# Matmuls of zeros left out around and inside a quantised stage

### What is the reference?

```python
x = _layernorm(x + _L0_attn_ref(x, ...))                                 # attention, 16 heads
x = _layernorm(x + _L0_xattn_ref(x, fside_BxS2xS2_0, ctx_1024))          # quantised stage
x = _layernorm(x + _L0_ffn_ref(x, Wg, Wu, Wd, Wr, temperature))          # router and 8 experts

def _smooth_quant_linear(x, w):                  # called twice by the quantised stage
    amax_x = jnp.max(jnp.abs(x), axis=0)
    amax_w = jnp.max(jnp.abs(w), axis=0)
    s = jnp.maximum(jnp.sqrt(jnp.maximum(amax_x, EPS) / jnp.maximum(amax_w, EPS)), EPS)
    xs, ws = x / s, w * s
    x_scale = jnp.maximum(jnp.max(jnp.abs(xs), axis=-1, keepdims=True), EPS) / QMAX
    w_scale = jnp.maximum(jnp.max(jnp.abs(ws), axis=-1, keepdims=True), EPS) / QMAX
    x_q = jnp.clip(jnp.round(xs / x_scale), -QMAX, QMAX)
    w_q = jnp.clip(jnp.round(ws / w_scale), -QMAX, QMAX)
    return x_q @ w_q.T * x_scale * w_scale.T

h = _smooth_quant_linear(x, gate_up)             # 512 columns in, 512 out
gate, up = jnp.split(h, 2, axis=-1)
out = _smooth_quant_linear(silu(gate) * up, down)     # 256 columns in, 512 out
```

### What does the change do?

The matmuls of zeros behind the last projection of the attention (10), and all in the quantised stage (5 at its start; 8 behind the turning of the tokens and 16 or 6 behind the spreading of the factors, in each of the two linears; 24 at its end) are dropped, 77 on each core. The 10 at the kernel's start stay. Nothing else is changed.

```diff
@@ front_phase, tensor
                     else:
                         fold_output(n)
-            keep_busy(nc, g, score[0], 10)
@@ quant_phase, tensor
         def _(pe):
-            keep_busy(nc, g, g.bank[7], 5)
             for i, w, n, tiles in LINEARS:
...
                     last.then_inc(top_mm, 1)
-                keep_busy(nc, g, g.bank[7], 8)
 
                 pe.wait_ge(factor_ready, 2 * i + 1)
                 spread(nc, scale_bank, factor[:, 1], g.ident, n).then_inc(spread_mm, 1)
                 pe.wait_ge(factor_ready, 2 * i + 2)
                 spread(nc, inverse_bank, factor[:, 0], g.ident, n).then_inc(spread_mm, 1)
-                keep_busy(nc, g, g.bank[7], 16 if i == 0 else 6)
                 def turn_tokens(half):
...
                     last.then_inc(out_mm, 1)
-            keep_busy(nc, g, g.bank[7], 24)
```

### What did one profiled run look like?

The page is one execution under the profiler, slowest core; times in us unless marked ns, Lnnn a source line. Parts: engine busy times, 40 slices in busy tenths (PEclk is TensorE's granted clock), DMA queues, the critical chain, the costliest instruction groups (busy, mean ns, idle before and its releaser), DMA issues. The chain is left out here.

```text
span 458.0 us, 6773 instructions; the slowest of 8 cores (456.1 to 458.0 us)
## 1 busy us (share of the span) xinstructions
PE 432.7 (94%) x2443; PEld 370.3 (81%) x2443; DVE 256.0 (56%) x654; ACT 262.6 (57%) x589; POOL 229.9 (50%) x187
## 2 busy tenths in 40 slices
PE   8989999999999999899999987878999999999994
PEld 4868779888888888788888844437999999999993
DVE  4584455475654675655565588783834433434435
ACT  5577975756866756769577417753635535435201
POOL 0273644443453356434521005328999897999300
PEclk9888888888888889999999999998999999999999
DMA  7897110210301202102000039800148547551001
GB/s 213 250 310 231 58 46 17 59 64 1 99 24 31 73 17 59 47 1 57 1 0 2 0 47 317 281 1 1 62 151 248 166 140 247 155 156 59 1 0 48
DMA packets 21250, 42.87 MB, mean 94 GB/s; under 512 B 1888, under 2 KB 4320, under 8 KB 21216
## 3 DMA queue, kind: packets, MB, share of 16 engines
q1 hardware_dynamic: 21216, 42.43, 30.6%
HBM read 41.90 MB, written 0.52 MB: 93 GB/s over the span
## 5 line engine op out<-in xcount | busy, mean ns | idle before, releaser
L247 POOL TENSOR_TENSOR vo_w_low<-vo_w,vo_hi 128x640 fp32r<-128x640 f32 x16 | 25.1, 1569 | 79.3 <-ACT vo_hi L241 79.3
L760 ACT ACTIVATE probs<-probs,neg_max 128x256 f32<-128x256 f32 (+1 forms) x64 | 35.6, 557 | 24.1 <-DVE neg_max L856 23.9
L1545 ACT ACTIVATE silu<-bank 128x256 f32<-128x256 f32 x32 | 12.2, 380 | 63.1 <-PE bank L107 63.1
L1635 DVE TENSOR_TENSOR bank<-bank,silu 128x256 f32<-128x256 f32 x32 | 13.8, 432 | 56.8 <-ACT silu L1545 56.5
L1673 POOL TENSOR_TENSOR expert_down_low<-expert_down,expert_down_hi 128x512 fp32r<-128x512 f32 x32 | 41.6, 1309 | 2.7 <-ACT expert_down_hi L1524 2.6
L871 DVE TENSOR_TENSOR pt_lo<-bank,pt_hi 128x512 fp32r<-128x512 f32 (+1 forms) x64 | 28.4, 485 | 24.9 <-ACT pt_hi L775 24.8
L1673 POOL TENSOR_TENSOR expert_gate_low<-expert_gate,expert_gate_hi 128x512 fp32r<-128x512 f32 x28 | 36.6, 1306 | 8.4 <-ACT expert_gate_hi L1524 4.3
L1673 POOL TENSOR_TENSOR expert_up_low<-expert_up,expert_up_hi 128x512 fp32r<-128x512 f32 x28 | 36.6, 1307 | 0.0
L106 PE MATMUL bank<-xt_lo,expert_up_hi 128*128 128x256 f32 x128 | 36.2, 283 | 0.0
L105 PE MATMUL bank<-xt_hi,expert_up_hi 128*128 128x256 f32 x128 | 36.2, 283 | 0.0
L107 PE MATMUL bank<-xt_hi,expert_up_low 128*128 128x256 f32 x128 | 36.2, 283 | 0.0
(11 more groups left out here) (323 smaller groups left out, 1388.0 us busy)
## 6 DMA issues: line engine op xcount, KB each, us to landing
expert_gate<-in_w_g SPq DMA_DIRECT2D x8, 1024.0 KB, 7.9
expert_up<-in_w_u SPq DMA_DIRECT2D x8, 1024.0 KB, 10.7
expert_down<-in_w_d SPq DMA_DIRECT2D x8, 1024.0 KB, 7.1
vo_w<-in_vo_w SPq DMA_DIRECT2D x8, 640.0 KB, 4.6
qk_w<-in_qk_w SPq DMA_DIRECT2D x8, 512.0 KB, 4.2
rope_w<-in_rope_w SPq DMA_DIRECT2D x8, 192.0 KB, 3.3
x_t<-in_x_t SPq DMA_DIRECT2D x4, 256.0 KB, 5.5
wa<-in_w_a SPq DMA_DIRECT2D x4, 256.0 KB, 6.2
```

The lines of the kernel that those rows point to most:

```text
L247: nc.gpsimd.tensor_tensor(g.vo_lo[j // 2 % 2][:, j % 2], g.vo_w[j // 2 % 2][:, j % 2], g.vo_hi[:, j % 2].bitcast(F32), ALU.subtract).then_ ...
L760: last = nc.scalar.activation(row, row, ACT.Exp, scale=-1.0, bias=neg_max[:, j % 2, q:q + 1], accum_out=row_sum[:, j % 2, q:q + 1])
L1545: nc.scalar.activation(silu[:, f % 2, :], gate_up[f][:, 0:T], ACT.Silu).then_inc(silu_ready, 1)
L1635: nc.vector.tensor_tensor(h, gate_up[f][:, T:], silu[:, f % 2, :], ALU.mult).then_inc(h_ready, 1)
```

### How fast was the old version?

| what | before |
| --- | --- |
| time, median of 2 runs | 459.97 us (459.96 to 459.97) |
| the profiled execution's own time | 459.86 us |
| its span, slowest core (all cores) | 458.0 us (456.1 to 458.0) |
| mean granted TensorE clock of the cores | 0.926 to 0.931 |
| TensorE busy, share of the span | 432.7 us, 94% |
| VectorE, ScalarE, GpSimd busy | 56%, 57%, 50% |
| chain that ended last: TensorE's share | 31% |

### Did it help?

New time over old: 1.0106, so slower.

The changed kernel takes 464.89 us (median), the kernel before beside it 460.02 us: 4.9 us more, a ratio of 1.0106 with a 95% interval of 1.0094 to 1.0118. It is slower, inside 2%.

The account below looks back on a forecast made before the run. The prediction took the quantised stage as bound by a chain of small steps between TensorE, VectorE and ScalarE, the experts by TensorE. Losses of 4.5, 1.5 and 0.5 us summed to +6.5: 466.5 us, 8 in 10 between 462.0 and 470.5.

Parts of the forecast that it names:

- The zeros lie off the path and dropping them gives nothing back: Quantised stage: TensorE still idled behind each group of zeros (1.05, 0.99, 1.33 us), so dropping them returns almost nothing directly.
- The clock is at 1.2 GHz for most of the stage, and the first linear loses 4.5 us: Quantised stage without zeros: TensorE idles, then works in bursts taking up to twice as long; first linear 4.5 us.
- The token transposes: First linear: about 1.0 us lost of the transposes' 1.97, as VectorE paces the rest.
- the transposes of the factors: First linear, the spread of the factors: 1.0 us lost of 1.09.
- The weights' transposes: First linear: 1.2 us lost of 1.97.
- The product: First linear: 1.3 us lost of 3.63, as that dense stretch may bring the clock back.
- The second linear loses 1.5 us: Second linear of the quantised stage: about half the columns and fewer tiles, so 1.5 us lost, an estimate.
- The experts' transposes lose 0.5 us: Ahead of the experts' products: transposes of 1.06 us lose 0.5 us at the lower clock.
- The experts begin at the lower clock in both kernels, so nothing is added there: Experts' start: the lower clock stands there with and without the zeros, so no loss is added.

### Why was the prediction right in direction and 1.6 us too high?

The main cause is TensorE's clock: without the zeros it falls to 1.2 GHz (granted 0.50) at the start of the quantised stage, again in its second linear and again ahead of the experts, and bursts that other engines wait for take twice as long. 464.89 us were measured, 4.9 us more than before; 466.5 was predicted, with 462.0 to 470.5 as the range. That the work of the zeros, and not their place in the stream, holds the clock is shown by the kernel with all 77 zeros at 16 columns instead of 512: it loses 5.6 us against the kernel before (452.9 us, the mean of two, against 447.3).

Below, a time "from the stage's start" counts from VectorE's first norm step of the quantised stage, and a median is that of the eight cores of one launch. The slowest core lost 2.0 us up to the reading of the first product, 1.7 from there through the second linear, 0.5 at the experts' transposes and 0.8 behind them, where the prediction had 4.5, 1.5, 0.5 and nothing. Point by point:

- *The zeros lie off the path and dropping them gives nothing back.* Held. The stage began 268.45 us into the span on the slowest core after, 268.49 before, and TensorE's wait ahead of the token transposes grew from 1.05 to 4.51 us, while they began at 270.73 against 270.79.
- *The clock is at 1.2 GHz for most of the stage, and the first linear loses 4.5 us.* The clock went as forecast (granted 0.50 from 270 to 285 us and from 300 to 305 on the slowest core), but the loss failed in size: the first linear lost 2.0 us up to the reading of the first product (22.24 us from the stage's start against 20.25, median of the cores). The token transposes cost 1.2 us (1.0 predicted) and the transposes of the factors 0.6 (1.0 predicted). The weights' transposes were to cost 1.2 and cost nothing: from VectorE's rounding of the weights to its clamping of the turned ones it was 3.79 us against 3.90, as its maxima and roundings of the tokens ran beside them. The product was to cost 1.3 and took 3.63 us in both kernels on the slowest core, with 0.3 us more ahead of the reading of its first tile: the clock rose during the dense run of 28 transposes ahead of it (0.80 in the 5 us from 285 us, 1.00 in the next 5).
- *The second linear loses 1.5 us.* About right: the median core lost 1.3 us, 1.1 of it from the second linear's maxima to the reading of its product, and the slowest 1.7. The figure was an estimate from the number of columns and tiles. The clock had fallen again behind the four short pairs of transposes with which this linear begins (0.73 from 295 to 300 us, 0.50 from 300 to 305).
- *The experts' transposes lose 0.5 us.* Right: 0.9 us longer in themselves (1.94 us against 1.06), of which the step behind them shows 0.5 (VectorE's first split of the tokens was 3.74 us later from the stage's start, 46.95 against 43.21, and the second norm ahead of it 3.28 us later).
- *The experts begin at the lower clock in both kernels, so nothing is added there.* This step failed: a reading of one core was taken for all. In the kernel before, only the profiled core, the slowest, fell there, and the other seven ran at 1.00. With the zeros out, all eight cores begin the experts at the lower clock, and the median core's loss grows by another 1.8 us up to the router's logits (from 3.74 to 5.56). The time shows less of it, because the slowest core sets it and the slowest core of before had such a fall already: from the first split of the tokens to the logits that core took 6.35 us and the slowest core of the changed kernel 7.19, which is 0.8 us.

That the sum came within 1.6 us is in part luck: the first linear was put 2.5 us too high, and the experts' start 0.8 too low.

With the zeros up to the first product put back alone, the kernel lost 3.2 us against the kernel before; with the later ones put back alone, 1.3. Each part pays for its own stretch.

Of the gate itself, the Trainium skill's page "TensorE: Matmul & The Clock Gate" (section "Part 1: The HAM clock gate") says that it passes either half or all of the pulses, by how busy the engine has lately been. The rows of the stage and of the experts' start agree: the experts' matmuls of 256 columns ran one each 0.21 us or one each 0.12 us, and a window of 5 us without a change in it reads 0.50 or 1.00. In the attention, which the change leaves alone, the windows of the kernel before read a third value (0.81 from 100 to 105 us).

### What carries over to other kernels?

Where TensorE works in bursts that other engines wait for, idle TensorE time is not free: read the granted clock of the stretch, and price each burst on the path at both levels before taking filler work out. Price a burst by what its reader has beside it: transposes that VectorE outlasted cost nothing at half clock, and a dense run can bring the clock back ahead of the next product. On eight cores read the clock and the start of the stretch on all of them: a fall on the slowest core adds to the time, but filling that one gap (8 more zeros) gained nothing here (a ratio of 0.9995), as another core was slowest by a late start and a fall elsewhere.

### What did the runs show of the hardware?

- Matmuls of 16 columns did not hold the clock: with 24 of them in 0.75 us ahead of a wait of 5.92 us the 8 transposes behind took 1.94 us; with 24 of 512 columns in 5.34 us, 1.06.
- Even with the full zeros a core can fall: in one launch of the kernel before, three of eight did, each at a different place (0.66 from 300 to 305 us on core 2, 0.83 from 280 to 290 on core 3, 0.74 from 310 to 315 on core 4), at a cost of 0.6 to 1.6 us by the router's logits (48.6, 48.8 and 49.6 us from the stage's start against 48.0 on the others). The Trainium skill's page "TensorE: Matmul & The Clock Gate" (section "Part 1: The HAM clock gate") says of the slow matmuls at a kernel's start that their number varies from run to run of one kernel. The rows here are of falls in mid-kernel, and differ from core to core of one launch.
- The zeros in front of the experts do not always hold the clock: with the later zeros put back alone, two cores of eight fell behind the 24 zeros (0.66 from 300 to 305 us on the slowest). With 5 zeros more there and 3 behind the experts' transposes, none of eight fell at that place (one profiled launch each).
- Why a fall strikes one core and not its neighbour at the same instructions stays open.
